# Where GpSimd subtracts the low parts of the recurrent weights, and where ScalarE converts their high parts

## What was changed

In `slot(i, u)` of GpSimd the block of eight subtractions at the end of slot 1 becomes a helper. Six matrices are subtracted in slot 1 behind the inverse deviations and ahead of the addition into `neg`, two at the same place in slot 2. ScalarE's eight conversions move from the end of slot 0 to the end of slot -1.

```diff
@@ GpSimd
+            def weights_low(ns):
+
+                for n in ns:
+                    pool.wait_ge(wfh_in, n + 1)
+                    nc.gpsimd.tensor_tensor(wfl[:, n], wf[:, n], wfh[:, n].bitcast(F32), ALU.subtract
+                                            ).then_inc(wfl_in, 1)
+
@@ slot(i, u) of GpSimd
                 if u == 1 and there(i - 2, IT):
                     old_part_of(i - 2)
+                if t == 1:
+                    weights_low(range(6))
+                if t == 2:
+                    weights_low(range(6, 8))
                 if there(t + 1):
                     s, v = t + 1, 1 - u
                     at_least(pool, min_in, s + 1)
@@
-                if u == 1 and slot_is(i, 0):
-
-                    for n in range(8):
-                        pool.wait_ge(wfh_in, n + 1)
-                        nc.gpsimd.tensor_tensor(wfl[:, n], wf[:, n], wfh[:, n].bitcast(F32), ALU.subtract
-                                                ).then_inc(wfl_in, 1)
@@ slot(i, u) of ScalarE, at its end
-                if u == 0 and slot_is(i, 0):
-
+                if t == -1:
                     act.wait_ge(ffn_come, 16)
                     for n in range(8):
                         nc.scalar.activation(wfh[:, n], wf[:, n], ACT.Copy).then_inc(wfh_in, 1)
```

## The computation

```python
qh, kh, vh = heads(layernorm(x) @ wq.T + bq), heads(ctx @ wk.T + bk), heads(ctx @ wv.T + bv)
s = softmax(keep_top_64_of_77(qh @ kh.T / 4))
x = x + tanh(g_xattn) * ((s @ vh) @ wo.T + bo)
y, c = layernorm(x), c0
for t in range(4):                       # y is (4, 1024, 256)
    f = sigmoid(y[t] @ wf.T + c @ uf.T + bf)
    i = sigmoid(y[t] @ wi.T + c @ ui.T + bi)
    g = tanh(y[t] @ wc.T + c @ uc.T + bc)
    c = f * c + i * g
x = x + tanh(g_ffn) * tanh(y @ wo2.T + c @ uo.T + bo2)
```

## The kernel as it stood

| what | value |
|---|---|
| median of 3 runs (lowest, highest) | 527.92 us (526.85, 528.37) |
| profiled execution: its time / its span | 527.38 / 525.7 us |
| busy VectorE (DVE) / TensorE (PE) / GpSimd (POOL) / ScalarE (ACT) | 92% / 86% / 64% / 57% |
| chain that ended last: DVE / POOL / PE | 81% / 6% / 4% |
| DMA of the recurrent weights, 2,048 KB | issued at 8.98 us, 8.8 us to landing |
| granted TensorE clock at 39-52 / 52-65 / 65-78 us | 0.60 / 0.76 / 0.72 |
| waits of VectorE of 66 to 480 us | four lines, none over 1.2 us |

### One profiled run, no edit

How to read it: one execution, slowest core, us unless ns; L and a number is a source line. 1 busy time by engine, 2 the same in 40 slices (tenths; PEclk the granted TensorE clock), 3 DMA queues, 4 the chain that set the end, 5 groups by cost and what they waited for, 6 DMA issues and landing times.

```text
span 525.7 us, 12113 instructions
## 1 busy us (share of the span) xinstructions
PE 450.8 (86%) x3260; PEld 390.0 (74%) x3260; DVE 486.0 (92%) x3397; ACT 301.5 (57%) x607; POOL 335.8 (64%) x448
## 2 busy tenths in 40 slices
PE   5766577998989898989899998989898989699860
PEld 3435456787979797878788887878797979599860
DVE  2799699999999999999999999999999999984677
ACT  2354455576665656565766665657666565537452
POOL 4683844467675857677676767676767574726754
PEclk9985778999999999999999999999999999989995
DMA  8542100000000000000000000000000000000224
GB/s 239 160 100 81 41 1 1 2 2 2 1 2 2 2 1 2 2 1 2 2 2 2 1 2 2 1 2 1 2 2 1 1 2 2 2 0 1 82 80 160
DMA packets 12866, 13.05 MB, mean 25 GB/s; under 512 B 1152, under 2 KB 12672, under 8 KB 12800
## 3 DMA queue, kind: packets, MB, share of 16 engines
q1 hardware_dynamic: 12800, 12.29, 7.8%
HBM read 8.10 MB, written 4.19 MB: 23 GB/s over the span
## 4 chain that ended last, share of the span: by engine, by line
DVE 81%; POOL 6%; PE 4%; issue 4%; ACT 2%; DMA 1%; SPq 1%; DVEq 0%; POOLq 0%; ACTq 0%
DVE top L509 26%; DVE neg L515 20%; DVE kept L515 19%; DVE negmin L548 8%; PE g_ps L920 2%; DVE st L535 2%; POOL wfl L392 2%; DVE xres L616 2%; DMA brow<-brows_dram 1%; DVE rden L564 1%; DVE mv L585 1%; POOL ve L334 1%; POOL rs L337 1%; PE s_ps L920 1%; DVE st L570 1%
## 5 line engine op out<-in xcount | busy, mean ns | idle before, releaser
L509 DVE MAX8 top<-neg 128x8 f32<-128x77 f32 x1024 | 149.2, 225 | 0.0
L515 DVE MATCH_REPLACE8 neg<-top,neg 128x77 f32<-128x77 f32 x512 | 107.8, 224 | 0.0
L515 DVE MATCH_REPLACE8 kept<-top,neg 128x77 f32<-128x77 f32 x512 | 106.9, 225 | 0.0
L367 POOL TENSOR_TENSOR neg<-neg,negmin 128x1232 f32<-128x1232 f32 x32 | 72.0, 2249 | 14.9 <-DVE negmin L548 14.9
L1038 PEld LDWEIGHTS c_ps<-vbd,probT 128*128 128x128 f32 (+1 forms) x640 | 76.1, 196 | 0.0
L1038 PE MATMUL c_ps<-vbd,probT 128*128 128x51 f32 (+2 forms) x640 | 76.1, 276 | 0.0
L663 ACT ACTIVATE probT<-pt_ps,escale 128x512 f32<-128x512 f32 x64 | 44.6, 698 | 36.3 <-PE pt_ps L882 36.2
L882 PE MATMUL pt_ps<-ident,kept 128*128 128x128 f32 x320 | 50.9, 288 | 9.2 <-ACT kept L718 5.7
L334 POOL TENSOR_SCALAR ve<-mv 128x1 f32<-128x1 f32 x64 | 16.8, 262 | 64.8 <-DVE mv L540 55.6
L969 PE MATMUL s_ps<-kbd,qT 64*128 64x154 f32 (+2 forms) x320 | 57.5, 407 | 0.0
L345 POOL TENSOR_TENSOR xres<-xres,attn 128x256 f32<-128x256 f32 x32 | 23.6, 736 | 52.1 <-ACT attn L713 52.1
(11 more groups left out here) (168 smaller groups left out, 1202.8 us busy)
## 6 DMA issues: line engine op xcount, KB each, us to landing
xres<-x_dram SPq DMA_DIRECT2D x16, 256.0 KB, 2.7
out_dram<-xres SPq DMA_DIRECT2D x16, 256.0 KB, 2.2
hpre<-w_ffn_dram SPq DMA_DIRECT2D x1, 2048.0 KB, 8.8
hpre<-w_attn_dram SPq DMA_DIRECT2D x1, 512.0 KB, 4.4
brow<-brows_dram SPq DMA_DIRECT2D x1, 384.0 KB, 5.0
hpre<-ctxT_dram SPq DMA_DIRECT2D x1, 308.0 KB, 3.0
wa<-w_attn_dram SPq DMA_DIRECT2D x1, 256.0 KB, 3.9
wa<-w_attn_dram SPq DMA_DIRECT2D x8, 32.0 KB, 3.0
```

The costliest lines, as they stand in the source:

```text
L367: nc.gpsimd.tensor_tensor(neg[:, v], neg[:, v], negmin[:, v].rearrange("p (h o) -> p h o", o=1) .broadcast_to([P, H, NK]), ALU.add).then_i ...
L509: done = nc.vector.max(top[:, h], neg[:, u, h])
L515: done = nc.vector.match_replace(dst[:, u, h], top[:, h], neg[:, u, h], -BIG)
```

## On the chip

Faster: a run takes 0.69% less time than it did.

The changed kernel takes 523.6 us (median of 15 runs, 522.54 to 526.74) where the kernel before, beside it, takes 527.7 us (15 runs, 526.02 to 528.99). The medians lie 4.1 us apart; the ratio, which is that of the means of the 15 runs each, is 0.9931 with a 95% interval of 0.9917 to 0.9945: of 527.7 us that is 3.6 us less, 2.9 to 4.4. The profiled execution took 524.31 us, its span is 522.6 us (before 525.7).

The account below looks back on a forecast made before the run. VectorE was taken to bound the kernel, busy 92% of the span; removing its 3.94 us wait in slot 2 was the only term: 527.9 - 3.9 = 524.0 us, range 522.8 to 525.6.

Parts of the forecast that it names:

- Six subtractions fit into the gap of slot 1.: GpSimd in slot 1: six subtractions (7.4 us) fill its 8.87 us of idle time before neg, ending 1.4 us inside.
- Subtractions beside VectorE's selection cost nothing extra: GpSimd in slot 1: unstated assumption that the six moved subtractions still take 7.4 us and nothing is pushed.
- The eight conversions fit before the scores of slot 1, the weights having landed at 17.8 us.: ScalarE, end of slot -1: conversions from 23.5 take 4.25 us of 4.84 us idle before the copy at 28.30.
- The last two subtractions hold the next addition into neg to 65.2, and VectorE wants it at 67.7.: GpSimd in slot 2: two subtractions (2.5 us) hold the next neg back 1.7 us, still before VectorE needs it.
- TensorE's clock in slot 3 could cost some tenths.: Slot 3's residual addition comes just in time; TensorE at 0.72 clock could cost some tenths of a us there.
- If the weights were not there in time, the scores would come over 7 us late, beyond a slack of some 3 us, and it would be 529 us.: Strongest way to slower: ScalarE stands at 23.5, delaying scores of slots 0 and 1; about 529 us, slower given 0.02.

## Review

### Why the prediction was right

It was that the kernel drops from 527.9 to 524.0 us, because VectorE, which sets the end, stands 3.94 us in slot 2 (a slot is the work on one tile of 128 rows) for a residual addition that GpSimd had only postponed. Measured: 527.7 to 523.6 us, ratio 0.9931 (0.9917 to 0.9945).

The main cause is that wait. The residual addition waited behind a block of eight subtractions to 60.08 us, though its input `attn`, the scaled attention output, was there at 54.13. Changed, it runs at 54.41, and VectorE goes from its matches into the statistics at 56.98 without standing, 3.88 us earlier than before (60.86). With the subtractions changed and ScalarE's conversions left where they were the ratio is 0.9940, with the conversions moved alone 1.0006 and the wait 3.92 us: all of it is GpSimd's order.

- "Six subtractions fit into the gap of slot 1." Right: 38.59 to 46.0 where 38.5 to 45.9 was said, and 1.50 us of idle time left. The gap was not the bound, though: with all eight there (9.87 us) GpSimd's addition into `neg`, the scores that VectorE selects from, began 1.0 us after VectorE's minimum instead of 0.1, and VectorE still did not wait. What counts is when VectorE wants the result, at 54.3, not when GpSimd's input is ready.
- "Subtractions beside VectorE's selection cost nothing extra", which the sum took for granted. Right: eight took 9.88 us before and 9.87 in the gap, and VectorE went from its slot 1 selection to the minimum in 5.70 us with six beside it (40.30 to 46.00) and in 5.69 without (40.17 to 45.86). The Trainium skill (SBUF — State Buffer, Who interferes with whom) says that a VectorE instruction with at most one SBUF input outside its two-port modes does not contend with GpSimd; the trace agrees.
- "The eight conversions fit before the scores of slot 1, the weights having landed at 17.8 us." Right: 23.11 to 27.4 us, no wait for the DMA, and the copy of the scores came 2.7 us later. That copy began at 30.11 instead of 28.30, since TensorE made the scores at the granted clock 0.50 there, in 3.24 us instead of 1.77; VectorE still had them at 31.4 and wanted them at 32.9. The conversions are not the reason: in a second profile of the same kernel the copy began at 28.28.
- "The last two subtractions hold the next addition into neg to 65.2, and VectorE wants it at 67.7." Right: 65.4 and 67.62. With six of them there instead of two VectorE waited 2.62 us and the ratio rose to 0.9986, so the room there was real, and 2.2 us of it, less than two subtractions, were left.
- "TensorE's clock in slot 3 could cost some tenths." Right, and the one thing that came back: VectorE waited 0.54 us in the profile of the changed kernel, 0.2 in another of the same kernel, and not at all with matmuls added that kept TensorE busy ahead and at the full clock. Over ten profiles, the kernel before among them, this loss goes with how long TensorE took for the four attention products (1.03 to 1.64 us) and not with where the subtractions stand. The sum had left it out, and the 3.9 us of it became 3.5 us between slot 0 and slot 4. That 524.0 us is nevertheless only 0.4 from the median says nothing about this term: the interval of the gain is 1.5 us wide.
- "If the weights were not there in time, the scores would come over 7 us late, beyond a slack of some 3 us, and it would be 529 us." The mechanism holds, its price was too high. With the weights issued so late that ScalarE stood 7.62 us, the scores were there at 36.3 us, 6.8 later than before the change (29.6), VectorE waited 3.17 us and the ratio was 1.0000: not slower. The slack of some 3 us was about right (6.8 - 3.17 is 3.6); but 524.0 and the 4 us that 7 leaves beyond 3 give 528 us, not 529.

That the gain is a threshold and not a rate: with eight, six and four subtractions at the end of slot 1, VectorE waited 3.94, 1.46 and 0 us. Half the block could have stayed.

No kernel that was run beats the changed one by more than the timing resolves. The best ratio, 0.9925 (0.9905 to 0.9944) with matmuls added only to hold TensorE's clock, overlaps 0.9931 (0.9917 to 0.9945). The changed kernel's profile loses another 0.23 us between slot 4 and the end, in one wait of VectorE for TensorE at 465.70 us, 1.41 us instead of 1.16. In the second profile of the same kernel it is 1.22, and over all fourteen profiles 0.75 to 1.74, without a link to the gain; what sets it is open.

### What to carry to other kernels

When one engine carries the end, look in its timeline for the few instructions that waited, and ask of each releaser when its own input was there: the difference is what another order of that engine can give, and it is bounded by the moment at which the bounding engine comes by, not by how much work is moved. Place the filler behind the operation that is wanted next, and count its room up to the consumer's arrival (here 54.3 us) less what stands between them (the addition, 2.25 us), not up to the end of the producer's idle time (47.4). Before turning one engine's order, read the order of every engine between it and the wait: turning TensorE's alone doubled the wait here, because ScalarE kept its own.

### What the runs showed of the hardware

The half clock came and went at moments that the program does not fix. In the same stretch after idle times of TensorE of 3.3 to 4.3 us the eight query products took 3.62 us in both profiles of the changed kernel, 3.60 with eight subtractions in the gap and 3.17 with the conversions put back, and the four attention products behind them 1.64, 1.23, 1.05 and 1.03. In the two profiles of the changed kernel the granted clock from 26.8 to 30.1 us, where the scores of slot 1 are made, was 0.50 and 1.00. The Trainium skill (TensorE: Matmul & The Clock Gate, What's actually happening) says that the clock is 1.2 GHz by default and that activity releases 2.4 GHz, with a moment of transition that varies from run to run; the trace agrees with 3.62 us after 3.26 us of idle time and 1.89 us when that time was filled with matmuls. So in this kernel's start-up phase a chain across TensorE ends up to 0.6 us earlier or later from profile to profile, which is as much as VectorE's wait behind it.
